# Forty expert tiles placed between the slots of the last two rounds, with the feed-forward part and the router in fp32

## The chip, the cores and the metric

The kernel runs on one core of a Trainium2 chip. The metric is the device time in microseconds (us), lower is better. Three runs of the kernel before took 2327.22, 2328.56 and 2332.91 us; their median is 2328.56 us. The profiled execution took 2332.13 us, of which the span from the first to the last instruction is 2330.4 us.

## The reference, cut to what matters

All arithmetic is on fp32 inputs. There are 128 sequences of 64 tokens with 128 features, so 8192 tokens.

```python
# block 1: cross-conditioned transformer block on layernorm(x)
h1 = adaln(x, t, ...);  x = mha(h1, h1, ...) + x          # 16 heads of 64
h2 = adaln(x, t, ...);  x = mha(h2, context, ...) + x
h3 = adaln(x, t, ...);  u = h3 @ w1 + b1                   # 128 -> 1024
a, gate = split(u);     x = (a * gelu(gate)) @ w2 + b2 + x # 512 -> 128
# block 2: mixture of experts on layernorm of the sum
q, k, v = split(layernorm(x) @ wqkv.T)                     # 3 x 8 columns
logits = einsum(softmax(q[:, None] * k), v)                # one per expert
top, idx = top_k(logits, 2); scores = softmax(top)
y = sum over the 2: scores * ((silu(x @ w1a.T) * (x @ w1g.T)) @ w2.T)   # 8 experts, hidden 352
out = x + y
```

## The kernel before, in words

**Chunks, rounds and slots.** The tokens are cut in NC = 16 chunks of CT = 512. `rounds` (L317) runs NC + 3 = 19 rounds, numbered 0 to 18: four written out, rounds 4 to 14 as a hardware loop, the last four written out. A round has four slots u = 0 to 3, and every engine has its own in-order program for a slot (`slot`: L742 on PE, L1067 on ACT, L1432 on DVE, L1675 on POOL). Slots 0 and 1 of round i hold the two halves of the first attention of chunk i, slots 2 and 3 the second attention of chunk i-1. Around these, stages of older chunks are hung in at fixed places (`STAGES`, L340, and the `hooks` tables): the feed-forward part of chunk i-2 begins in slot 2 and fills slot 3 (`glu_up` L695, `glu_down` L703, `glu_act` L1005, `glu_mul` L1297), the router of chunk i-3 lies in slots 1 to 3 (`router` L707, `place` L713, `top_first`, `top_second`, `counts`, `place_out` L1341 to L1373), and `scatter` (L1659) sends the rows of a routed chunk to the experts' regions in HBM. A stage waits on semaphores for the stage before it on another engine. In rounds 17 and 18 no attention is left: only the ends of chunks 14 and 15 run, one stage waiting for the other.

**Products.** Weights and activations of the keys, of the feed-forward part and of the router are kept as two fp32r numbers, a high and a low part. `mm3` (L263) makes a product of three fp32r matmuls; the line of the trace is L266. ACT writes the high part (`ln_hi` L996, `glu_split` L1015), DVE the low part (`ln_lo` L1244, `glu_split_lo` L1301). The value products (`project`, L676) are plain fp32 matmuls, which the trace shows as two records each.

**Experts.** After o_done of all chunks, SP loads the weights of the 8 experts (`load_experts` L429, in round 17, 17 DMAs), and `experts` (PE L725, ACT L1047) transposes them into WE in rounds 17 and 18, as `EXPERTS` (L288) says. The tables that tell each tile of 128 rows its place and its expert are made on DVE: `table_a` to `table_d` (L1388 to L1430), for the first group (chunks 0 to 11, 104 tiles) in slots 1 and 2 of round 17. `pads` (L1669) fills the rows' ends. After round 18, POOL clears two pads (L1700, L1702), and 144 tiles follow in bodies of TB = 8. For tile n PE issues `up(n)` (L866, L867), `turn_x(n+1)`, `turn_u(n-1)`, `down(n-2)` (`tiles_pe`, L886); ACT copies the turned x, does silu and scales the result; DVE does `copy_u(n-1)` and `gate_mul(n)` (L1495, L1489); POOL computes tags and scatters the result. `up` has two pairs of banks, so `up(n)` waits for the gate product of tile n-2:

```python
pe.wait_ge(sil_done, n - 1)
pe.wait_ge(u_done2, n - 1)
```

SP loads the rows of a body (`load_tiles` L499, 8 DMAs). The 40 tiles of the second group (chunks 12 to 15) run beside the last sum of the first group: after the 8 loads of a body SP stores three summed chunks and loads three (L547 to L552), DVE adds them (`combine` L1497).

Of the kernel before, what the change touches and what calls it, by code (L numbers as in the profile page):

```python
# [13 lines left out]
P = 128  # L14
# [3 lines left out]
def pixart_block_moe(nc, t_in, out):  # L18
# [57 lines left out]
    with ctx:  # L76
# [40 lines left out]
        rows = sb("rows", [P, 2, NT, RW])  # L117

        with ExitStack() as phase_a:
# [3 lines left out]
            Mw = [sa(f"M{a}", [P, 2, H, D], F32R) for a in range(2)]  # L123
            Vw = [sa(f"V{a}", [P, H, D]) for a in range(2)]
            W1 = sa("W1", [P, 2, 2 * DFF], F32R)
            W2 = sa("W2", [P, 2, FT, D], F32R)
            WR = sa("WR", [P, 2, 3 * E], F32R)
# [3 lines left out]
            with ExitStack() as working:  # L131
# [6 lines left out]
                hk = sw("hk", [P, 2, CT], F32R)  # L138
                hf = [sw(f"hf{k}", [P, CT]) for k in range(2)]
# [3 lines left out]
                x_in = sw("x_in", [P, NT, D])  # L143
                c_in = sw("c_in", [P, NT, D])
                h1 = sw("h1", [P, NT, D])
                mod = sw("mod", [P, NT, 2 * D])
                h3 = sw("h3", [P, 2, CT], F32R)
                tmp = sw("tmp", [P, NT, D])
                res = sw("res", [P, NT, D])
                gl = sw("gl", [P, 2, CT], F32R)  # L150
# [7 lines left out]
            with ExitStack() as staging:  # L158
# [4 lines left out]
                raw1 = sg("raw1", [P, 2 * DFF])  # L163
                raw2 = sg("raw2", [P, FT, D])
# [8 lines left out]
        with ExitStack() as phase_b:  # L173
            def sbb(name, shape, dt=F32):
                return sb(name, shape, dt, phase_b)
            WE = sbb("WE", [P, E, WS])
            skip = sbb("skip", [P, 6750])
            raw_1 = sbb("raw_1", [P, E, 6, P])
            raw_2 = sbb("raw_2", [P, E, F])
# [7 lines left out]
            TMX = TB * BODIES[0]  # L187
            tb1 = sbb("tb1", [P, E, CT * (GROUPS[0][1] - GROUPS[0][0]) // P])
            tb2 = sbb("tb2", [1, 2, TMX, E])
            tb3 = sbb("tb3", [1, 4, TMX])  # L190
            cb = [[sbb(f"cb{q}{k}", [P, NT * D]) for k in range(3)] for q in range(4)]
# [40 lines left out]
        hx_lo = [sem(f"hx_lo{k}") for k in range(4)]  # L232
# [3 lines left out]
        ff_done, gel, glu, glu_hi, glu_lo = sem("ff_done"), sem("gel"), sem("glu"), sem("glu_hi"), sem("glu_lo")  # L236
# [12 lines left out]
        ld_e, eu_pe, eu_act, w_pad = sem("ld_e"), sem("eu_pe"), sem("eu_act"), sem("w_pad")  # L249
# [6 lines left out]
        cb_sum, cb_done = sem("cb_sum"), [sem(f"cb_done{q}") for q in range(4)]  # L256
# [31 lines left out]
        EXPERTS = {(NC + 1, 2): (0, 2), (NC + 1, 3): (2, 5), (NC + 2, 0): (5, E)}  # L288
# [46 lines left out]
        def t_free(i, u, p):  # L335
# [5 lines left out]
                  ((2, 2, "back2", y2_done), (4, 3, "ln4", hx_lo[3]), (7, 3, "router", mix_cp)),  # L341
                  ((2, 2, "ln3", hx_lo[2]), (6, -1, "ln1", hx_lo[0])),
# [16 lines left out]
        def tmp_free(i, u):  # L359


            if u == 0 and ok(i - 3):
                return [(glu_lo, FT * (i - 2))]
            if u == 1 and ok(i - 3):
                return [(st_x1, 16 * (i - 2)), (nrm[3], i - 2)]
            if u == 2 and ok(i - 2):
                return [(st_u, 16 * (i - 1))]
            if u == 3 and ok(i - 2):
                return [(glu_lo, FT * (i - 2) + 1)]
# [10 lines left out]
        def _(sp):  # L380
# [9 lines left out]
            sp.dma_start(raw1[:], t_in["L0_xcond_ff_w1"]).then_inc(ld_m, 16)  # L390
            sp.dma_start(raw2[:], t_in["L0_xcond_ff_w2"].rearrange("(t p) n -> p t n", p=P)).then_inc(ld_m, 16)
# [4 lines left out]
            sp.wait_ge(su_act, NSU + 2)  # L396
            sp.wait_ge(su_dve, NSU + 2)
# [31 lines left out]
            def load_experts():  # L429

                sp.wait_ge(o_done, 4 * NC)
                for e in range(E):
                    sp.dma_start(raw_1[:, e, 0:5, :], t_in["L0_ffn_w1"][e, 0:5 * P, :].rearrange("(j p) n -> p j n", p=P)).then_inc(ld_e, 16)
                    sp.dma_start(raw_1[0:2 * F - 5 * P, e, 5, :], t_in["L0_ffn_w1"][e, 5 * P:2 * F, :]).then_inc(ld_e, 16)
                sp.dma_start(raw_2[:], t_in["L0_ffn_w2"].rearrange("e o f -> o e f")).then_inc(ld_e, 16)

            def round_(i):
# [15 lines left out]
                if isinstance(i, int) and i == NC + 1:  # L453
                    load_experts()
                if ok(i - 3):
                    sp.wait_ge(x1_done, i - 2)
                    sp.dma_start(x1_s[i - 3], tmp[:]).then_inc(st_x1, 16)

                if ok(i - 2):
                    if isinstance(i, int):  # L460
                        sp.wait_ge(st_y1, 16 * min(i, NC))
                    sp.dma_start(res[:], y1_s[i - 2]).then_inc(ld_y1, 16)
                    sp.wait_ge(y2_done, i - 1)
# [3 lines left out]
                if ok(i - 2):  # L467
                    sp.wait_ge(u_done, i - 1)
                    sp.dma_start(u_s[i - 2], tmp[:]).then_inc(st_u, 16)
                if ok(i):  # L470
# [28 lines left out]
            def load_tiles(d):  # L499

                row_regs = [sp.alloc_register(f"row{next(serial)}") for r in range(TB)]
                for k in range(TB // 4):
                    sp.reg_load(row_regs[4 * k:4 * k + 4], rowtab[0:1, 4 * k:4 * k + 4] if isinstance(d, int) and d == 0
                                else rowtab[0:1, bass.ds(TB * d + 4 * k, 4)])
                for r in range(TB):
                    if not first(d):
                        sp.wait_ge(y_cp, TB * d + r - TB + 1)
                        sp.wait_ge(tg_cp, TB * d + r - TB + 1)
                    at = sp.snap(row_regs[r], donate=True, min_val=0, max_val=rows_s.shape[0] - P)
                    sp.dma_start(xr[:, r, :], rows_s[bass.ds(at, P), :]).then_inc(xl[r], 16)  # L510
                for r in range(TB):
                    sp.free_register(row_regs[r])
# [9 lines left out]
            def store_cb(c, q, nth):  # L522

                sp.wait_ge(cb_done[q], nth)
# [6 lines left out]
            sp.wait_ge(tb_done, 1)  # L531
            sp.wait_ge(st_rows, 16 * 2 * NT * GROUPS[0][1])
            sp.wait_ge(st_pad, 16 * E)
            sp.wait_ge(st_dm, 16 * NG)
            sp.wait_ge(eu_pe, 3 * E)
            load_tiles(0)
            with sp.Fori(1, START[1]) as d:
# [9 lines left out]
            with sp.Fori(1, BODIES[1] - 1) as b:  # L547
                load_tiles(b + START[1])
                for q in range(3):
                    store_cb(3 * b - 3 + q, q, b)  # L550
                for q in range(3):
                    load_cb(3 * b + q, q, b)  # L552
            load_tiles(START[2] - 1)
            for q in range(3):
                store_cb(GROUPS[0][1] - 3 + q, q, BODIES[1] - 1)
# [3 lines left out]
            for q in range(4):  # L559
                store_cb(GROUPS[1][0] + q, q, 1 if q == 3 else BODIES[1])  # L560
# [5 lines left out]
        def _(pe):  # L566
# [128 lines left out]
            def glu_up(c, f):  # L695
# [3 lines left out]
                for bank, col in ((psS[0], f * P), (psS[1], DFF + f * P)):  # L699
                    mm = mm3(bank[:], lambda k: W1[:, k, col:col + P], lambda k: h3[:, k, :])  # L700
                mm.then_inc(ff_done, 1)

            def glu_down(c, f):  # L703
                pe.wait_ge(glu_lo, FT * c + f + 1)
                mm3(psM[:], lambda k: W2[:, k, f, :], lambda k: gl[:, k, :], first=f == 0, last=f == FT - 1).then_inc(f2_done, 1)
# [1062 lines left out]
```

## Time and profile before

| | |
|---|---|
| median of 3 runs | 2328.56 us |
| the profiled execution | 2332.13 us |
| its span | 2330.4 us |
| PE busy | 2128.4 us, 91% of the span |
| DVE, ACT, POOL busy | 54%, 55%, 35% |
| granted TensorE clock, mean of the span | 0.959 of full speed |

The table is of the whole span, and a share of busy time in it is a mean over stages with different limits. The stages are: set-up to about 55 us, the rounds until about 1937 us, the expert tiles until about 2311 us, then the sum of the last four chunks.

### The profile page before, as it was taken

The page shows a single profiled execution, that of the slowest core. Times are in us where ns is not written, and L with a number is a line of the kernel's source. Part 1 is how long each engine was busy: PE and PEld are TensorE (multiplying, and loading weights), DVE is VectorE, ACT ScalarE, POOL GpSimd, SP SyncE. Part 2 cuts the span into 40 slices and gives each one's busy share as a digit, 9 for nine tenths or more (in the row PEclk, how much of TensorE's full clock was granted, in tenths as well). Part 3 has the DMA queues.
Part 4 walks back from the last instruction along what each step waited for, and adds up shares of the span by engine and source line. Part 5 has one row for each costly group of instructions (what it writes and reads, how often), then busy time and mean ns, then how long its engine had stood idle before and what let it go on. Part 6 is the DMA issues. An engine that isn't in the chain of part 4 may idle for free. (4 is left out here: it accounts for less than half of the span.)

```text
span 2330.4 us, 39202 instructions
## 1 busy us (share of the span) xinstructions
PE 2128.4 (91%) x11308; PEld 1392.0 (60%) x11309; DVE 1267.6 (54%) x3228; ACT 1277.4 (55%) x2453; POOL 820.5 (35%) x1024
## 2 busy tenths in 40 slices
PE   4899999999999999999999999999998457998986
PEld 4555666666666666666666666666655235776764
DVE  3454656565666656565756565666555243444454
ACT  3565666565666666666666666666655133443432
POOL 1222323424332433333333424332323234445443
PEclk8999999999999999999999999999998668999998
DMA  4112212112122122121212112121111311221255
GB/s 126 41 28 50 50 41 50 51 47 63 38 58 55 45 57 61 46 50 46 50 49 51 46 51 63 40 55 50 55 38 36 103 32 42 54 56 53 72 171 164
DMA packets 145566, 135.93 MB, mean 58 GB/s; under 512 B 15562, under 2 KB 117482, under 8 KB 145451
## 3 DMA queue, kind: packets, MB, share of 16 engines
q1 hardware_dynamic: 136170, 116.42, 18.7%
q0 software_dynamic: 9280, 18.28, 2.3%
q8 instruction: 35, 0.57, 0.1%
q14 instruction: 81, 0.66, 0.1%
HBM read 90.82 MB, written 40.67 MB: 56 GB/s over the span
## 5 line engine op out<-in xcount | busy, mean ns | idle before, releaser
L1582 POOL TENSOR_TENSOR pr<-pr,sm 128x512 f32<-128x512 f32 x256 | 263.2, 1047 | 770.9 <-DVE sm L1198 770.9
L676 PE MATMUL ps<-tt,V 128*128 128x512 f32 x1024 | 503.7, 597 | 4.4 <-ACT tt L930 4.4
L930 ACT ACTIVATE kp<-ps 128x512 f32<-128x512 f32 x512 | 296.1, 600 | 201.1 <-PE ps L266 176.7
L1188 DVE TENSOR_REDUCE mx<-ps 128x8 f32<-128x512 f32 x256 | 176.9, 691 | 339.7 <-PE ps L629 336.5
L658 PE MATMUL ps<-pt,h_tm 64*128 64x256 f32 x2048 | 291.5, 404 | 2.1 <-ACT pt L930 2.1
L629 PE MATMUL ps<-kp,hf 128*64 128x256 f32 x2048 | 277.0, 392 | 5.6 <-ACT kp L930 2.8
L930 ACT ACTIVATE tt<-ps 128x512 f32<-128x512 f32 x512 | 274.1, 588 | 4.9 <-PE ps L658 4.9
L266 PE MATMUL ps<-hk,M 128*128 128x512 f32 x768 | 252.0, 451 | 27.0 <-DVE pr L1191 24.9
L266 PE MATMUL ps<-cT,M 128*128 128x512 f32 x768 | 267.5, 471 | 0.0
L676 PEld LDWEIGHTS ps<-tt,V 128*128 128x128 f32 x1024 | 184.5, 191 | 98.9 <-issue 71.7
L930 ACT ACTIVATE pt<-ps 128x512 f32<-128x512 f32 x256 | 153.6, 600 | 152.2 <-PE ps L641 149.9
L958 ACT ACTIVATE pr<-pr 128x512 f32<-128x512 f32 x256 | 162.0, 633 | 129.3 <-DVE pr L1191 127.6
L658 PEld LDWEIGHTS ps<-pt,h_tm 64*128 64x128 f32 x2048 | 176.8, 186 | 70.5 <-issue 52.2
L266 PEld LDWEIGHTS ps<-hk,M 128*128 128x128 f32 x768 | 144.4, 192 | 104.7 <-issue 73.4
L266 PEld LDWEIGHTS ps<-cT,M 128*128 128x128 f32 x768 | 142.3, 189 | 95.3 <-issue 76.0
L629 PEld LDWEIGHTS ps<-kp,hf 128*64 128x64 f32 x2048 | 124.6, 136 | 117.9 <-DVE pr L1191 60.8
L1495 DVE COPY uT<-ps 128x384 f32<-128x384 f32 x144 | 80.3, 558 | 201.2 <-PE ps L874 126.8
L1191 DVE TENSOR_TENSOR pr<-ps,mx 128x512 f32<-128x512 f32 x256 | 177.0, 692 | 8.7
L641 PEld LDWEIGHTS ps<-ident,pr 128*128 128x128 f32 x1024 | 113.6, 141 | 107.9 <-issue 82.1
L1713 POOL DMA_INDIRECT y_s<-yo,tg x144 | 144.7, 1005 | 77.2 <-POOL tg L1709 61.5
L641 PE MATMUL ps<-ident,pr 128*128 128x128 f32 x1024 | 164.1, 283 | 4.5 <-ACT kp L930 2.5
L1196 DVE TENSOR_REDUCE sm<-pr 128x8 f32<-128x512 f32 x256 | 167.7, 655 | 0.0
(219 smaller groups left out, 2993.1 us busy)
## 6 DMA issues: line engine op xcount, KB each, us to landing
mod<-emb_s SPq DMA_DIRECT2D x96, 256.0 KB, 4.3
xr<-rows_s SPq DMA_DIRECT2D x144, 66.0 KB
cb<-y_s SPq DMA_DIRECT2D x32, 256.0 KB, 5.7
x_in<-in_x_dram SPq DMA_DIRECT2D x16, 256.0 KB, 4.4
xn_s<-x_in SPq DMA_DIRECT2D x16, 256.0 KB, 2.1
h_tm<-h_tm SPq DMA_DIRECT2D x32, 128.0 KB
res<-xn_s SPq DMA_DIRECT2D x16, 256.0 KB, 2.8
c_in<-in_ctx_dram SPq DMA_DIRECT2D x16, 256.0 KB, 4.5
```

What stands on the lines that cost most here:

```text
L266: mm = nc.tensor.matmul(ps, w(i), m(j), start=(first and n == 0), stop=(last and n == 2))
L629: mm = nc.tensor.matmul(psS[p % 2][64 * s:64 * s + 64, half * HH * 64:(half + 1) * HH * 64].rearrange("p (h k) -> p h k", h=HH), hf[u // 2 ...
L641: mm = nc.tensor.transpose(psT[:, k * P:(k + 1) * P], pr[:, p, k * P:(k + 1) * P], ident[:])
L658: mm = nc.tensor.matmul(pst[par][:].rearrange("p (h r k) -> p h r k", h=4, r=2)[:, :, s, :], tm[rows, (par + s) % 2, p, :], pt[rows, p % 2 ...
L676: mm = nc.tensor.matmul(psO[:], Vw[a][:, g * HG + h, :], tt[:, h % 2, h // 2, :], start=(g == 0 and h == 0), stop=(g == 1 and h == HG - 1))
L930: return nc.scalar.activation(o, i, ACT.Copy)
L958: nc.scalar.activation(pr[:, p, :], pr[:, p, :], ACT.Exp, scale=SCALE).then_inc(exp_done, 1)
L1188: nc.vector.tensor_reduce(mx[:, p % 2, :], heads(psS[p % 2][:]), AX_X, ALU.max).then_inc(max_done, 1)
L1191: tensor(heads(pr[:, p, :]), heads(psS[p % 2][:]), mx[:, p % 2, :].unsqueeze(2).broadcast_to([P, HG, 64]), ALU.subtract).then_inc(sub_done, 1)
L1196: nc.vector.tensor_reduce(sm[:, p, :], heads(pr[:, p, :]), AX_X, ALU.add).then_inc(sum_done, 1)
L1582: tensor(v, v, sm[:, p, :].unsqueeze(2).broadcast_to([P, HG, 64]), ALU.mult).then_inc(prob_done, 1)
L1713: nc.gpsimd.indirect_dma_start(y2_s, bass.IndirectOffsetOnAxis(ap=tg[:, r:r + 1], axis=0), yo[:, r, :], None, bounds_check=bound, oob_is_e ...
```

## The change

- **Feed-forward part and router in fp32.** W1, W2, WR, h3 and gl hold one fp32 number each. `glu_up`, `glu_down` and `router` issue one fp32 matmul where `mm3` stood. `glu_split`, `glu_split_lo`, the low part of ln3 and ln4 and the splitting of W1 and W2 in the set-up are gone; gl is double-buffered, and the gelu writes to it directly.
- **Experts' weights earlier.** They are loaded at the end of round 15 and in round 16 through 4 buffers, and transposed in slot 0 of round 16, one expert after each head, through 2 banks. The table is made in slots 1 and 2 of round 16, the first 8 tiles' rows are loaded at its end, and `pads(0)` runs there. The memsets are on DVE in slot 3 of round 16.
- **Forty tiles early.** Every engine runs tiles 0 to 39 at the ends of seven slots, as `GAPS` says. These tiles use one pair of banks: `up(n)` waits for the gate product of tile n-1. From tile 41 on both pairs are used. SP's loads of their rows are put between its other transfers.
- **Stores and loads of the sums** in the second group stand after the 3rd, 6th and 8th row load of a body.

The diff, cut to its core:

```diff
+        GAPS = {(NC + 1, 0): (0, 4), (NC + 1, 1): (4, 12), (NC + 1, 2): (12, 16), (NC + 1, 3): (16, 20),
+                (NC + 2, 0): (20, 24), (NC + 2, 1): (24, 32), (NC + 2, 2): (32, 40)}
+        EARLY_TILES = 40
+        def alone(n):
+            return isinstance(n, int) and n <= EARLY_TILES
...
-            sp.wait_ge(su_act, NSU + 2)
-            sp.wait_ge(su_dve, NSU + 2)
+            sp.wait_ge(su_act, NSU)
+            sp.wait_ge(su_dve, NSU)
...
-                if isinstance(i, int) and i == NC + 1:
-                    load_experts()
+                if isinstance(i, int) and i == NC:
+                    load_experts(RAWS, E)
+                if isinstance(i, int) and i == NC + 2:
+                    load_some(18, 26)
...
+                if isinstance(i, int) and i == NC - 1:
+                    load_experts(0, RAWS)
+                if isinstance(i, int) and i == NC:
+                    first_tiles()
...
                 for r in range(TB):
+                    sp.dma_start(xr[:, r, :], load_tile(TB * d + r, regs[r])).then_inc(xl[r], 16)
+                    if then and r in (2, 5, 7):
+                        then((2, 5, 7).index(r))
...
-                load_tiles(b + START[1])
-                for q in range(3):
-                    store_cb(3 * b - 3 + q, q, b)
-                for q in range(3):
-                    load_cb(3 * b + q, q, b)
+                load_tiles(b + START[1], lambda q: sum_chunk(b, q))
...
                 for bank, col in ((psS[0], f * P), (psS[1], DFF + f * P)):
-                    mm = mm3(bank[:], lambda k: W1[:, k, col:col + P], lambda k: h3[:, k, :])
+                    mm = nc.tensor.matmul(bank[:], W1[:, col:col + P], h3[:], start=True, stop=True)
...
-                    mm = mm3(psM[:, t * 3 * E:(t + 1) * 3 * E], lambda k: h3[:, k, t * P:(t + 1) * P], lambda k: WR[:, k, :])
+                    mm = nc.tensor.matmul(psM[:, t * 3 * E:(t + 1) * 3 * E], h3[:, t * P:(t + 1) * P], WR[:], start=True, stop=True)
...
+            def up(n, r, v):
+                pe.wait_ge(xt_cp, n + 1)
+                if not (isinstance(n, int) and n < 2 - alone(n)):
+                    pe.wait_ge(sil_done, n - 1 + alone(n))
+                    pe.wait_ge(u_done2, n - 1 + alone(n))
+                b = 0 if alone(n) else r % 2
...
+            def gap(lo, hi):
+                if lo == 0:
+                    pe.wait_ge(tb_done, 1)
+                    pe.wait_ge(w_pad, 2)
+                    pe.wait_ge(eu_act, 3 * E)
+                    pe.wait_ge(o_out[1], NC)
+                    turn_x(0, 0, 1)
+                tiles_pe(lo, hi - lo)
...
+                    if isinstance(i, int) and (i, u) == (NC, 0):
+                        expert_turn(h)
...
-                if isinstance(i, int) and (i, u) in EXPERTS:
-                    experts(*EXPERTS[i, u])
+                if in_gap(i, u):
+                    gap(*GAPS[i, u])
...
-                if isinstance(i, int) and i == NC + 1 and u == 1:
+                if isinstance(i, int) and (i, u) == (NC, 1):
                     table_a(0)
                     table_b(0)
-                if isinstance(i, int) and i == NC + 1 and u == 2:
+                if isinstance(i, int) and (i, u) == (NC, 2):
                     table_c(0)
                     table_d(0)
...
-            with pe.Fori(1, START[1]) as d:
-                tiles_pe(d)
+            tiles_pe(EARLY_TILES, TB)
+            with pe.Fori(EARLY_TILES // TB + 1, START[1]) as d:
+                tiles_pe(TB * d, TB, body=d)
```

## Rows read from the trace of the kernel before

**Rows 1.** Windows by stage: window, then its length, busy of each engine.

```profile
core 0: us, PE busy (x) PEld busy (x) DVE busy (x) ACT busy (x) POOL busy (x), PEclk, DMA share, GB/s
1440.00:1549.20 109.20, 107.14 (x567) 66.98 (x565) 67.50 (x177) 69.04 (x124) 39.09 (x44) 1.00 0.20 51
1826.30:1937.80 111.50, 41.78 (x166) 30.98 (x166) 38.94 (x130) 27.69 (x58) 37.65 (x47) 0.60 0.25 73
1937.80:2034.60 96.80, 94.16 (x545) 72.63 (x546) 39.16 (x79) 40.77 (x119) 43.54 (x74) 0.97 0.19 50
```

**Rows 2.** Timeline of PE in slot 3 of one round: start, length, form, count.

```profile
1613.56 0.86 PE L266 MATMUL ps<-hk,M 128*128 128x512 f32 x3
1614.26 1.02 PE L676 MATMUL ps<-tt,V 128*128 128x512 f32 x2
...
1616.51 2.74 PE L676 MATMUL ps<-tt,V 128*128 128x512 f32 x6
1619.08 0.60 PE L641 MATMUL ps<-ident,pr 128*128 128x128 f32 x4
```

**Rows 3.** Timeline of PE: a router in fp32r, and a place in fp32.

```profile
901.50 1.40 PE L266 MATMUL ps<-WR,h 128*128 128x24 f32 x12
902.75 2.82 PE L676 MATMUL ps<-tt,V 128*128 128x512 f32 x6
...
1600.78 0.40 PE L722 MATMUL ps<-ms,tri 128*128 128x32 f32 x2
...
1601.24 1.64 PE L266 MATMUL ps<-h,W 128*128 128x512 f32 x6
```

**Rows 4.** Timelines of DVE and of SP's queue in the set-up.

```profile
35.55 0.29 DVE L1174 TENSOR_SCALAR emb<-ps 128x128 f32<-128x128 f32 x1 [0.96 <-ACT emb L930]
...
38.41 0.34 SPq L398 DMA_DIRECT2D emb_s<-emb  x1
```

**Rows 5.** Windows: table_a and table_b, table_c and table_d, one expert's transposes.

```profile
1849.50:1855.60 6.10, 2.39 (x11) 1.91 (x10) 5.76 (x14) 1.53 (x2) 4.53 (x4) 0.50 0.11 43
1866.70:1872.90 6.20, 1.88 (x8) 1.00 (x6) 5.82 (x12) 2.75 (x5) 4.98 (x5) 0.50 0.13 44
...
1891.80:1893.90 2.10, 1.45 (x9) 0.96 (x9) 0.00 (x0) 1.34 (x4) 1.64 (x2) 1.00 0.19 64
```

**Rows 6.** Timeline of DVE in slots 2 and 3 of round 16; brackets: idle before.

```profile
1751.87 0.69 DVE L1188 TENSOR_REDUCE mx<-ps 128x8 f32<-128x512 f32 x1 [1.30 <-PE ps L629]
...
1772.89 0.69 DVE L1188 TENSOR_REDUCE mx<-ps 128x8 f32<-128x512 f32 x1 [0.70 <-PE ps L629]
...
1776.95 0.69 DVE L1188 TENSOR_REDUCE mx<-ps 128x8 f32<-128x512 f32 x1 [2.65 <-PE ps L629]
```

**Rows 7.** Timeline of PE and ACT in rounds 17 and 18 and at tile 0.

```profile
1845.41 1.12 PE L683 MATMUL ps<-ident,rows 128*128 128x128 f32 x4 [18.44 <-DVE tmp L1270]
...
1936.67 0.45 PE L859 MATMUL ps<-ident,xr 128*128 128x128 f32 x1 [13.69 <-POOL ux L1702]
...
1941.01 1.28 ACT L1122 ACT_TABLE_LOAD   x1
```

**Rows 8.** Timeline of PE and DVE in the stage of the tiles.

```profile
2001.24 0.76 PE L866 MATMUL ps<-WE,xT 128*128 x2
2001.84 0.75 PE L867 MATMUL ps<-WE,xT 128*128 x2
...
2003.54 0.76 PE L866 MATMUL ps<-WE,xT 128*128 x2
...
2001.25 0.52 DVE L1489 TENSOR_TENSOR ux<-ps,sl 128x352 f32<-128x352 f32 x1
```

**Rows 9.** The chain that ended last, in the second group: start, length.

```profile
2245.04 0.85 PE ps L866 x2
2266.48 0.85 PE ps L866 x2
2288.31 1.54 PE ps L866 x2
```

More of the change, by code:

```diff
@@ L559, in _ @@
             for q in range(4):
[L560 removed]
+                store_cb(GROUPS[1][0] + q, q)
             for q in range(4):
@@ new lines, in _, with expert, turn_x @@
+            WEf = WE[:].rearrange("p e f -> p (e f)")
+            bA, bG, bX, bU, bY = (psum[3], psum[0]), (psum[4], psum[1]), psum[5], psum[6], (psum[7], psum[2])
+            kept = [pe.alloc_register(f"kept{r}") for r in range(2)]
+            def expert(reg):
+                return pe.snap(reg, donate=True, min_val=0, max_val=(E - 1) * WS)
+            def turn_x(n, r, nth):
+                pe.wait_ge(xl[r], 16 * nth)
+                if not first(n):
+                    pe.wait_ge(xt_cp, n)
+                nc.tensor.transpose(bX[:, 0:P], xr[:, r, 0:D], ident[:]).then_inc(xt_pe, 1)
@@ new lines, in turn_u, with down @@
+            def turn_u(n, r):
+                pe.wait_ge(u_done2, n + 1)
+                if not first(n):
+                    pe.wait_ge(ut_cp, n)
+                for k in range(3):
+                    mm = nc.tensor.transpose(bU[:, k * P:(k + 1) * P], ux[:, r % 2, k * P:(k + 1) * P], ident[:])
+                mm.then_inc(ut_pe, 1)
+            def down(n, r, v):
+                pe.wait_ge(ut_cp, n + 1)
+                if not (isinstance(n, int) and n < 2 - alone(n)):
+                    pe.wait_ge(y_cp, n - 1 + alone(n))
+                b = 0 if alone(n) else r % 2
+                for k in range(3):
+                    mm = nc.tensor.matmul(bY[b][:, 0:D], uT[:, r % 2, k * P:(k + 1) * P], WEf[:, bass.ds(v + 2 * F + k * P, P)],
+                                          start=k == 0, stop=k == 2)
+                mm.then_inc(y_pe, 1)
@@ new lines, in tiles_pe @@
+            def tiles_pe(n0, count, last=False, body=None):
+                regs = [pe.alloc_register(f"w{next(serial)}") for r in range(count)]
+                for k in range(0, count, 4):
+                    pe.reg_load(regs[k:k + 4], wtab[0:1, bass.ds(n0 + k, 4)] if not isinstance(n0, int) else wtab[0:1, n0 + k:n0 + k + 4])
+                vs = [expert(reg) for reg in regs]
+                r0 = n0 % TB if isinstance(n0, int) else 0
+                if not first(n0):
+                    earlier = [pe.snap(kept[k], min_val=0, max_val=(E - 1) * WS) for k in range(2)]
+                for k in range(count):
+                    n, r = n0 + k, (r0 + k) % TB
+                    up(n, r, vs[k])
+                    if not (last and k == count - 1):
+                        turn_x(n + 1, (r + 1) % TB, (n + 1) // TB + 1 if isinstance(n, int) else body + 1 + (k + 1) // TB)
+                    if not (first(n0) and k < 1):
+                        turn_u(n - 1, (r - 1) % TB)
+                    if not (first(n0) and k < 2):
+                        down(n - 2, (r - 2) % TB, vs[k - 2] if k >= 2 else earlier[k])
+                if last:
+                    turn_u(TILES - 1, TB - 1)
+                    for k in (2, 1):
+                        down(TILES - k, TB - k, vs[count - k])
+                else:
+                    for k in range(2):
+                        pe.reg_mov(kept[k], vs[count - 2 + k])
+                for reg in regs:
+                    pe.free_register(reg)
@@ L924, in _ @@
-            tiles_pe(START[2] - 1, last=True)
+                tiles_pe(TB * d, TB, body=d)
+            tiles_pe(TILES - TB, TB, last=True)
         @block.scalar
@@ L1102, in slot @@
                     out_attn(li - 1, 1)
-                if isinstance(i, int) and (i, u) in EXPERTS:
-                    experts(*EXPERTS[i, u])
+                if in_gap(i, u):
+                    gap(*GAPS[i, u])
             ln_hi(0, 0)
```

492 lines of the change are left out of this document (227 added, 265 removed).

## Prediction

> **What bounds the kernel now.** I read the windows by stage first. In a round of the loop PE is busy 107.1 of 109.2 us at full clock [rows 1]: the rounds are bound by PE's throughput, so every instruction time added there is paid. In rounds 17 and 18 PE is busy 41.8 of 111.5 us with a mean granted clock of 0.60; the first 40 tiles after them take 96.8 us with PE busy 94.2 [rows 1]. So the change moves work out of a full stage into a hollow one, and pays in another full one for it. The timelines then show what hollows the tail: one wait of 18.4 us, in which SP's 17 weight DMAs stand ahead of the y1 load, and one of 13.7 us for the last scatters and two memsets ahead of tile 0 [rows 7]. The rest are links between engines.
>
> **Part by part.**
>
> *fp32 in the rounds.* Three fp32r matmuls take 1614.26 - 1613.56 = 0.70 us, an fp32 product (1619.08 - 1616.51) / 3 = 0.857 us [rows 2]. A chunk has 12 such products (8 up, 4 down): 12 x 0.157 = 1.88 us. The feed-forward parts of chunks 0 to 14 lie in PE-bound rounds: 15 x 1.88 = 28.3 us. The router's 12 small matmuls take 1.25 us; two fp32 products of 32 columns take 0.46, so four of 24 columns about 0.92 [rows 3]: 14 x 0.33 = 4.6 us back. **+23.7 us.** The removed splits (ACT and DVE) lie beside PE and are costed at nothing: PE covers them. Without that cover DVE's six of a chunk, none shorter than the gate product's 0.52 us [rows 8], would be worth 3 us a round.
>
> *Set-up.* The store of emb waits for the splits of W1 and W2; emb itself is done at 35.84, the store starts at 38.41 [rows 4]. **-2.6 us.**
>
> *Transposes into round 16.* One expert takes PE 1.45 us busy within a cycle of 2.1 us [rows 5]. In slot 0 of round 16 a value product of 0.857 us can cover the wait for a bank, so I take 1.45 x 8 = **+11.6 us**. Bounds: 8 (nine transposes back to back, about 1 us an expert) and 8 x 2.1 = 17.
>
> *Tables into round 16.* They take 6.1 and 6.2 us of DVE [rows 5], now right ahead of the row maxima of slots 2 and 3. DVE's slack there is 1.3, 0.7 and 2.65 us [rows 6], and a removed low part ahead of each gives 0.7, an earlier first up product 0.7 more: 12.3 - 4.65 - 2.1 = **+5.5 us**. Behind the late maxima stand PE's third scores, then ACT's exp. Bounds 2 and 12. `pads(0)` on POOL costs nothing: POOL waits there for DVE. The last products of chunks 14 and 15 in fp32: **+1 us**. SP's four new groups of loads in round 16 stand ahead of the x1 store and the y1 load of chunk 14; PE's 11.6 us cover them; without that they would cost four expert cycles, 4 x 2.1 = 8 us.
>
> *Tail.* Before, from `back2` of chunk 15 to tile 40: 111.5 + 96.8 = 208.3 us [rows 1]. What replaces it:
>  - 40 tiles in one pair of banks. In the steady cycle `up` follows `up` after 2.30 us; the gate product of the tile whose `up` began at 2001.24 - 2.29 = 1998.95 ends at 2001.77, so with one bank pair the next `up` can start 2.82 us after the last, plus 0.1 us of signalling [rows 8]: 40 x 2.92 = 117 us.
>  - The links of the slots that stay. From 111.5 go the 18.4 us behind the weight DMAs, 13.7 + 1.1 us ahead of tile 0 (its scatters now run beside tiles 40 and on), 12.3 us of tables, about 8 us of transposes that stood in the chain (the part of 8 x 2.1 not lying beside the gelu chain, an estimate), 2 us of low parts: 56 left. The last tile's transposes and `down` (1.1 us) run beside each link of the seven slots: 48.
>  - Clock. After a wait PE is at times found at the lower of the clock's two levels (1.2 against 2.4 GHz): in the second group one body starts with 1.54 us in a line that has 0.85 in the bodies before [rows 9], and the tail's mean of 0.60 says that it was there for most of that time [rows 1]. Each of the 8 slots still has such a wait, in front of the first tile: 8 x 2.1 = 17 us, 2.1 being one tile and a half at 1.4 us extra (`up` takes 1.2 us at full clock, so as much again is lost, and 0.2 behind it). It is an estimate, between nothing and 4.
>  - Registers and a table load: a body costs (96.8 - 40 x 2.30) / 5 = 1.0 us over its tiles, of which about 0.4 per gap is uncovered: 3 us. The silu's table load, 1.28 us [rows 7], stands in the first tile's cycle of each gap, beside DVE's own backlog in four of seven: 1 us net.
>  Sum 186 us. **-22.3 us.** Bounds: 165 us for the new tail (no clock loss, registers or table load) and, with every tile at the lower level, rival 2's price and twice that.
>
> The page "ScalarE: Activation LUTs" of the Trainium skill (What ACT_TABLE_LOAD costs) gives 2.66 us for a switch of tables with its drain; the trace shows a load of 1.28. By the page the seven gaps would cost up to 10 us more.
>
> *Second group.* Bodies begin 21.4 and 21.8 us apart [rows 9] where 8 tiles and the loop need 8 x 2.30 + 0.7 = 19.1: 2.3 to 2.7 us lost in each of three bodies, and the last begins at the lower level, some 1.5 us more (1.4 us a tile, as above). SP's stores and loads in a row delay the next row loads; spread out, each block is a third as long, and a row has some 3 of its ring's 8 tiles of slack. **-9 us**, bounds -11 and 0.
>
> Sum: 23.7 - 2.6 + 11.6 + 5.5 + 1 - 22.3 - 9 = **+7.9 us**. Against the profiled execution (2332.1 us, its span 2330.4 and 1.7 us around it) that is 2340 us; the median of the three runs is 3.6 us lower, 2328.56, so I predict 2336 us. A measurement of this kernel tells 0.3% (7 us) from no change.
>
> **Rivals.**
> 1. *The tail keeps the full clock and the transposes hide* (faster). With a tile every 2.92 us PE is busy 2.29 / 2.92 = 78% in a gap, against 37% before. If that holds the clock and 3 us of transposes vanish: 8 - 17 - 3 = -12, 2317 us. For it: the steady rounds never leave the upper level in spite of a 2 us wait per round. Against: 0.60 in the tail now. It decides when fewer than three of the eight slots show the lower level. Chance 0.27.
> 2. *The serial tiles pull the clock down* (slower). If half of the 40 tiles run at the lower level, each takes about 4.7 us (2.92 plus 1.2 for `up` and 0.6 for transposing), so 20 x 1.8 = 36 us in place of 17: +27, 2355 us. It decides if the mean clock of the gaps is under 0.8. Chance 0.15. The page "TensorE: Matmul & The Clock Gate" of the Trainium skill (A second HAM failure mode: psum-queue depth-cycling) says that short idles between groups of matmuls which cycle through PSUM banks can make the clock swing between its levels. That is this mechanism; no row of before has such a pattern to show it.
> 3. *Rows come late.* SP loads rows for tiles 8 to 39 behind waits for chunk 15's stages, and its queue has no slack there. Two stops of a landing each and the links behind: +12, 2348 us. Against: each load is issued some 4 tiles before its use. Chance 0.08.
>
> **How the numbers follow.** The forecast has 0.50, with its own range 2322 to 2348 from the bounds of the transposes, tables, clock and second group taken together. Faster by over 7 us: rival 1, 0.27, and little of the forecast, 0.02. Within: 0.24 of the forecast. Slower: 0.24 of the forecast, rivals 2 and 3: 0.47. Range 2312 to 2358.
>
> **What would show it.** A round of 110.7 us instead of 109.2; L695's products as two records of fp32, 0.857 us apart. No DVE work under L1247 for ln3 and ln4. Slot 0 of round 16 about 28 us instead of 16.5. No 18 us wait ahead of `ln4` of chunk 14. 186 us from `back2` of chunk 15 to tile 40, tiles in gaps 2.9 us apart. Body starts of the second group 19.1 us apart. A round that isn't longer would make the prediction wrong in its first step; a tail under 170 or over 205 us in its main one.

## The result and the profile after

The kernel after takes 2349.11 us (median of 7 runs) against 2328.56 us: a ratio of 1.0096 with a 95% interval of 1.0082 to 1.0111, so 19 to 26 us more. Slower was forecast, and the time lies in the range, but the point (2336) was 13 us short. The profiled execution of after took 2349.75 us, its span is 2348.0 us, 17.6 more than before's 2330.4.

The windows of after by stage (columns as in [rows 1]): a round; slot 0 of round 16 with the transposes; the first gap (tiles 0 to 3); from `back2` of chunk 15 to tile 40; the body of tile 40; the body of tile 48.

```profile
core 0: us, PE busy (x) PEld busy (x) DVE busy (x) ACT busy (x) POOL busy (x), PEclk, DMA share, GB/s
1398.60:1509.70 111.10, 109.05 (x549) 64.82 (x548) 62.38 (x169) 66.09 (x117) 38.03 (x43) 0.99 0.19 50
1756.70:1781.70 25.00, 22.36 (x113) 13.87 (x109) 4.31 (x18) 14.22 (x31) 1.88 (x2) 0.93 0.44 127
1867.00:1884.90 17.90, 11.92 (x44) 7.59 (x43) 2.95 (x6) 5.25 (x12) 2.86 (x7) 0.81 0.05 15
1884.90:2050.10 165.20, 120.25 (x578) 84.59 (x576) 58.55 (x172) 55.55 (x134) 62.22 (x98) 0.92 0.14 40
2050.10:2079.50 29.40, 23.59 (x112) 17.80 (x112) 8.26 (x18) 9.10 (x25) 16.19 (x23) 0.79 0.17 49
2079.50:2098.60 19.10, 18.60 (x113) 14.64 (x113) 7.97 (x17) 8.05 (x25) 9.39 (x16) 1.00 0.22 57
```

A round takes 111.1 us in place of 109.2. The tail runs at a higher clock: 0.91 from the last value product of slot 0 of round 17 to tile 40, where before had 0.77 over the same work, its 40 tiles included (the 0.60 of [rows 1] is without them). The surprise is the fifth row: one body of 8 tiles takes 29.4 us, the next 19.1.

Where the 17.6 us come from, by marks that both traces have. The shift at a mark is its time after, less its time before:

| stretch | shift gained in it, us |
|---|---|
| to the first product of the keys (54.75, now 52.34) | -2.4 |
| to `place` in round 15 (1709.85, now 1732.02) | +24.6 |
| to the keys of slot 2 of round 16 (1742.52, now 1781.67) | +17.0 |
| to `place` in round 16 (1786.70, now 1830.74) | +4.9 |
| to the last value product of slot 0 of round 17 (1824.88, now 1867.02) | -1.9 |
| to `up` of tile 40 (2034.60, now 2050.15) | -26.6 |
| to `up` of tile 104, the second group (2198.43, now 2225.58) | +11.6 |
| to the last scatter of results (2312.38, now 2330.07) | -9.5 |
| to the end of the span | -0.1 |

**In the rounds.** PE in slot 3 of two rounds of after, each behind the same wait of 2.06 us (bracket: idle time before, and what ended it):

```profile
1063.81 1.63 PE L268 MATMUL ps<-hk,M 128*128 128x512 f32 x6 [2.06 <-DVE pr L1236]
1065.34 0.40 PE L757 MATMUL ps<-ms,tri 128*128 128x32 f32 x2
...
1174.19 2.19 PE L268 MATMUL ps<-hk,M 128*128 128x512 f32 x6 [2.06 <-DVE pr L1236]
1176.17 0.47 PE L757 MATMUL ps<-ms,tri 128*128 128x32 f32 x2
1176.45 0.61 PE L758 MATMUL ps<-mc,allone 128*128 128x32 f32 x2
1176.88 1.87 PE L735 MATMUL ps<-h,W 128*128 128x512 f32 x2
```

The same six products take 1.63 and 2.19 us: in the second round PE is at the lower of its two levels (1.2 GHz, against 2.4) for some 3 us. The windows over the two places (columns as above):

```profile
1063.50:1067.50 4.00, 3.69 (x15) 2.36 (x15) 3.83 (x10) 3.88 (x7) 3.02 (x4) 1.00 0.00 0
1174.50:1178.50 4.00, 4.00 (x12) 2.82 (x11) 3.04 (x11) 3.54 (x7) 3.21 (x4) 0.57 0.00 0
```

This happens in 7 of the 12 rounds from the `place` at 397.3 us to that of round 15, and in two of before. One of those two, at 506 us, lasts twice as long and makes its round 112.1 us, 3.1 more than its neighbours.

**In slot 0 of round 16.** PE at the first two experts' transposes, with one row of ACT, and PE further on:

```profile
1758.91 0.33 PE L781 MATMUL ps<-ident,raw 128*128 128x128 f32 x1
1758.58 2.06 ACT L986 ACTIVATE tt<-ps 128x512 f32<-128x512 f32 x4 [1.68 <-PE ps L693]
1761.19 0.33 PE L784 MATMUL ps<-ident,raw 128*128 128x128 f32 x1 [1.95 <-ACT WE L986]
...
1761.61 0.63 PE L776 MATMUL ps<-ident,raw 128*128 128x128 f32 x4
1762.10 0.47 PE L779 MATMUL ps<-ident,raw 128*128 128x128 f32 x1
...
1766.24 0.27 PE L779 MATMUL ps<-ident,raw 128*128 128x128 f32 x1
```

The first expert waits 1.95 us for its bank, because ACT has four attention copies (2.06 us) to make ahead of the copy that frees the bank; then PE is at the lower level (a transpose takes 0.47 where a later one takes 0.27).

**In the gaps.** PE at two tiles of the gap of slot 1 of round 17, then ACT's copy of the turned x and silu, and DVE's gate product, between them:

```profile
1898.44 0.85 PE L807 MATMUL ps<-WE,xT 128*128 x2 [0.60 <-DVE ux L1477]
1899.13 0.75 PE L808 MATMUL ps<-WE,xT 128*128 x2
1899.73 0.27 PE L799 MATMUL ps<-ident,xr 128*128 128x128 f32 x1
1899.84 0.49 PE L815 MATMUL ps<-ident,ux 128*128 128x128 f32 x3
1900.16 0.83 PE L824 MATMUL ps<-WE,uT 128*128 x6
1901.60 0.85 PE L807 MATMUL ps<-WE,xT 128*128 x2 [0.60 <-DVE ux L1477]
1900.04 0.28 ACT L986 ACTIVATE xT<-ps 128x128 f32<-128x128 f32 x1 [1.78 <-PE ps L799]
1900.21 0.46 ACT L1123 ACTIVATE sl<-ps 128x352 f32<-128x352 f32 x1
1900.84 0.51 DVE L1477 TENSOR_TENSOR ux<-ps,sl 128x352 f32<-128x352 f32 x1
```

A tile every 3.15 us, not 2.92: [rows 8] gave 2.82 plus one signal, but silu starts behind ACT's copy of the turned x. From the end of silu to the gate product pass 0.17 us, and from the gate product's end to the next `up` 0.25 us.

**At tile 40.** The chain of work that ended last, then PE and ACT, then POOL's timeline, over the same 10 us ("remote": the profile knows no releaser):

```profile
2056.89 0.46 ACT sl L1123
2057.35 3.59 another core or an unknown queue
...
2060.99 4.22 another core or an unknown queue
...
2065.23 0.29 ACT xT L986
2065.64 1.54 PE ps L807 x2
```

```profile
2058.70 0.27 PE L799 MATMUL ps<-ident,xr 128*128 128x128 f32 x1
2060.96 0.37 ACT L1129 ACTIVATE yo<-ps,xr 128x128 f32<-128x128 f32 x1 [3.62 <-remote]
2065.23 0.28 ACT L986 ACTIVATE xT<-ps 128x128 f32<-128x128 f32 x1 [3.90 <-remote]
```

```profile
2051.13 0.98 POOL L1712 DMA_INDIRECT rows_s<-rows,ridx  x1 [0.49 <-issue]
2052.41 0.96 POOL L1712 DMA_INDIRECT rows_s<-rows,ridx  x1 [0.30 <-issue]
...
2059.99 0.96 POOL L1712 DMA_INDIRECT rows_s<-rows,ridx  x1 [0.30 <-issue]
```

While POOL issues the eight row scatters of chunk 15, one every 1.26 us, and in the 4 us behind them ACT and DVE wait for products that PE's records show as issued by 2059.1: 3.6 and 4.2 us, and PE restarts at the lower level. The first of these waits ends 0.01 us behind POOL's last scatter of the eight. The profile does not name what holds them. It is no row that comes late: the loads of tiles 41 to 45 were issued between 2032 and 2046, and PE had transposed the rows of tile 43 at 2058.70. The pads of the second group, also eight in a row, do the same to the body of tile 80 in both kernels (30.1 us before, 31.3 after).

### The profile page after: what moved, and what is told of

Same layout as the page of the kernel before. It is cut to its first block and busy times, and to the rows that moved or that the text cites. A ratio compares the mean times of both kernels' runs of the same rounds, so it can differ in the third digit from the quotient of the medians.

```text
span 2348.0 us, 38251 instructions
## 1 busy us (share of the span) xinstructions
PE 2168.0 (92%) x11052; PEld 1357.1 (58%) x11053; DVE 1203.8 (51%) x3132; ACT 1243.0 (53%) x2384; POOL 818.9 (35%) x1022
## 5 line engine op out<-in xcount | busy, mean ns | idle before, releaser
L268 PE MATMUL ps<-hk,M 128*128 128x512 f32 x768 | 278.6, 486 | 27.0 <-DVE pr L1236 24.8
L664 PE MATMUL ps<-kp,hf 128*64 128x256 f32 x2048 | 279.8, 395 | 13.1 <-DVE pr L1236 10.1
L268 PE MATMUL ps<-cT,M 128*128 128x512 f32 x768 | 274.7, 481 | 0.0
```

The lines of the kernel that those rows point to most:

```text
L268: mm = nc.tensor.matmul(ps, w(i), m(j), start=(first and n == 0), stop=(last and n == 2))
L664: mm = nc.tensor.matmul(psS[p % 2][64 * s:64 * s + 64, half * HH * 64:(half + 1) * HH * 64].rearrange("p (h k) -> p h k", h=HH), hf[u // 2 ...
```

## The experiments

The ratios are to the kernel before, run on the same chip each time; its medians there were 2324 to 2329 us, so medians of different rows are not compared. The last column is the stretch from the last value product of slot 0 of round 17 to `up` of tile 48 in the profile, which holds the tail and 48 tiles. b_spread, b_sums and b_both leave it as it is in before, and their 226.9 to 228.3 us beside 228.7 show how far it moves by itself.

| kernel | median, us | ratio, interval | against before, us | stretch, us |
|---|---|---|---|---|
| before | 2328.56 | 1 | 0 | 228.7 |
| after | 2349.11 | 1.0096, 1.0082 to 1.0111 | +22 | 212.5 |
| b_fp32 | 2340.31 | 1.0068, 1.005 to 1.0085 | +16 | 224.4 |
| b_spread | 2321.25 | 0.9985, 0.9975 to 0.9995 | -3 | 228.3 |
| b_sums | 2316.22 | 0.9972, 0.9959 to 0.9986 | -7 | 226.9 |
| a_spread | 2333.13 | 1.0036, 1.0017 to 1.0055 | +8 | 204.3 |
| a_split | 2322.46 | 0.9978, 0.9964 to 0.9992 | -5 | 190.1 |
| a_e32 | 2341.78 | 1.0068, 1.0048 to 1.0088 | +16 | 205.1 |
| a_all | 2312.58 | 0.993, 0.9917 to 0.9944 | -16 | 182.9 |
| a_e8 | 2334.2 | 1.0035, 1.0021 to 1.005 | +8 | 196.9 |
| c_e8 | 2315.69 | 0.9964, 0.9952 to 0.9977 | -8 | 190.5 |
| b_both | 2315.4 | 0.9943, 0.993 to 0.9957 | -13 | 227.0 |
| b_load | 2301.63 | 0.9904, 0.9882 to 0.9925 | -22 | 219.4 |
| b_best | 2295.1 | 0.9874, 0.9853 to 0.9896 | -29 | 218.8 |

### The fp32 products alone: b_fp32

```diff
-                    mm = mm3(bank[:], lambda k: W1[:, k, col:col + P], lambda k: h3[:, k, :])
+                    mm = nc.tensor.matmul(bank[:], W1[:, col:col + P], h3[:], start=True, stop=True)
...
-                mm3(psM[:], lambda k: W2[:, k, f, :], lambda k: gl[:, k, :], first=f == 0, last=f == FT - 1).then_inc(f2_done, 1)
+                nc.tensor.matmul(psM[:], W2[:, f, :], gl[:, f % 2, :], start=f == 0, stop=f == FT - 1).then_inc(f2_done, 1)
```

The router and all splits go likewise.

> The kernel before with the feed-forward part and the router in fp32 and nothing else. My theory, corrected by the profile after: the fp32 products cost 1.55 us a round by their durations, and about 0.3 us a round more because PE is found at the lower clock level behind the 2.06 us wait of slot 3; so a round of 110.8 to 111.2 us against 109.02, and 24 to 27 us in all, less 2.6 us of set-up and some 2 us in the tail (no low parts of ln3 and ln4): +20 to +23 us. Rival: the lower level in slot 3 comes from something else of the change, and the products cost only their durations: rounds of 110.6 us, +17 to +19 us, and no lower level in slot 3 in more rounds than the one or two of before.

`place` comes 110.4 to 112.0 us apart, 111.1 on average, and PE is at the lower level in slot 3 in 6 of the 12 rounds. So the lower level comes with this edit, not with the rest of the change. Whether the fp32 products do it or the changed length of a round, it doesn't tell. The total, +16 us (12 to 20), is below the 20 to 23 expected: the rounds came out as expected (+20.0 us up to `place` in round 15), and the profile then loses over half of it again in the tail and the second group, which isn't placed.

### POOL's bursts: a_spread and b_spread

```diff
+                    if extra and r % 2:
+                        extra[r // 2]()
...
-            pads(1)
-            with pool.Fori(START[1] - 3, START[2] - 1) as d:
+            tiles_pool(START[1] - 3, extra=[lambda e=e: pads(1, e, e + 1) for e in range(4)])
+            tiles_pool(START[1] - 2, extra=[lambda e=e: pads(1, e, e + 1) for e in range(4, 8)])
+            with pool.Fori(START[1] - 1, START[2] - 1) as d:
```

In a_spread the eight row scatters of chunk 15 are put into the bodies of tiles 40 and 48 in the same way.

> The kernel after, with the 8 row scatters of chunk 15 issued one by one behind every second tile of the bodies of tiles 40 and 48, and the 8 pads of the second group likewise behind every second tile of the bodies of tiles 80 and 88. In the profile after, the body of tile 40 takes 29.4 us and that of tile 80 31.3 us, where others take 19.0: while POOL issues 8 indirect DMAs in a row (1.26 us each), PE's products are told of as done up to 6 us late. Theory A (the burst itself stalls the tiles): without bursts these bodies take 19 to 21 us, and the kernel becomes 16 to 22 us faster than after, about 2327 to 2333 us. Theory B (POOL's time is what is missing, 10.1 us for 8 of them): with 4 more issues of 1.26 us in each of four bodies each of these takes 5 us longer, and the time stays at about 2349. Theory C (the stall is that of entering a body written out or a loop, at tiles 40 and 80): both long bodies stay at 29 and 31 us.

> The kernel before, with the 8 pads of the second group one by one behind every second tile of the bodies of tiles 80 and 88. Theory A (the burst stalls the tiles): the body of tile 80 takes 19 to 20 us in place of 30.1, and the kernel becomes 9 to 11 us faster than before, about 2318 us. Theory B (POOL's time is missing) and theory C (the entry of new code): no change within 2 us.

Windows of a_spread over the bodies of tiles 40 and 80:

```profile
core 0: us, PE busy (x) PEld busy (x) DVE busy (x) ACT busy (x) POOL busy (x), PEclk, DMA share, GB/s
2047.80:2071.10 23.30, 21.68 (x112) 16.46 (x112) 8.27 (x17) 9.13 (x25) 11.12 (x18) 0.88 0.16 47
2150.50:2170.40 19.90, 18.95 (x112) 14.67 (x112) 8.93 (x21) 7.57 (x24) 11.34 (x18) 1.00 0.21 57
```

29.4 became 23.3 and 31.3 became 19.9, and the kernel is 14 us faster than after, where 16 to 22 were expected. The same eight DMAs, one per second tile, cost little: the burst is what stalls, not POOL's sum of work nor the entry into new code. In the body of tile 40 no wait of PE over 0.6 us is left behind its first product, but it still starts at the lower level (clock 0.88). And theory B holds in part. In b_spread the body of tile 80 falls from 30.1 to 20.1 us, while those of tiles 88 and 96 grow from 19.0 to 21.7 and 20.7, so the profile gains 6 us and the timing 3, of the 9 to 11 expected. What the burst holds up inside the chip stays open.

### The order of the sums: b_sums

```diff
+                    if then and r in (2, 5, 7):
+                        then((2, 5, 7).index(r))
...
-                load_tiles(b + START[1])
-                for q in range(3):
-                    store_cb(3 * b - 3 + q, q, b)
-                for q in range(3):
-                    load_cb(3 * b + q, q, b)
+                load_tiles(b + START[1], both)
```

> The kernel before, with the stores and loads of the summed chunks put behind the 3rd, 6th and 8th row load of a body, and nothing else. From the profiles: from the first body of the second group to the last scatter of results before takes 111.0 us and after 100.6. If the order of SP's queue alone does it: -9 to -11 us, about 2318 us, with body starts 19.4 to 21 us apart. Rival: the gain came from elsewhere (the clock, or the phase in which the group is entered), and it is under 3 us.

The bodies of the second group start 22.8, 20.9, 19.6 and 19.1 us apart (before: 23.1, 23.5, 21.4, 21.8). The order of SP's queue makes this gain: from tile 104 to the last scatter it is 9.0 us in the profile. The timing's 7 us are less than the 9 to 11 expected, with an upper end of 9.5.

### The wait inside up: a_split

```diff
                     pe.wait_ge(sil_done, n - 1 + alone(n))
-                    pe.wait_ge(u_done2, n - 1 + alone(n))
                 b = 0 if alone(n) else r % 2
                 nc.tensor.matmul(bA[b][:, 0:F], xT[:, r % 2, :], WEf[:, bass.ds(v, F)], start=True, stop=True)
+                if not (isinstance(n, int) and n < 2 - alone(n)):
+                    pe.wait_ge(u_done2, n - 1 + alone(n))
```

> The kernel after, with the wait for the gate product of tile n-1 put between the two products of up(n) instead of ahead of both: the first product needs only the bank that the silu of tile n-1 has read. In the gaps of after a tile comes every 3.15 us: up 1.2, the copy of the turned x ahead of the silu, silu 0.46, the gate product 0.52 behind it, and PE waits 0.60 us for the last. With the wait moved, PE has 2.3 us of work of its own per tile and the gate product lies beside the first product: a tile every 2.3 to 2.45 us. If the gaps' time stands in the chain in full (theory): 40 x 0.7 to 0.8 = 28 to 34 us less, but not below what the stages' own links take: 20 to 34 us faster than after. Rival: tiles in the gaps mostly cover waits of the stages, so that a shorter tile opens these waits again: under 10 us faster.

PE of a_split in the same gap:

```profile
1891.55 0.85 PE L806 MATMUL ps<-WE,xT 128*128 x2
1892.24 0.76 PE L809 MATMUL ps<-WE,xT 128*128 x2
...
1894.01 0.85 PE L806 MATMUL ps<-WE,xT 128*128 x2
1894.70 0.76 PE L809 MATMUL ps<-WE,xT 128*128 x2
...
1896.48 0.85 PE L806 MATMUL ps<-WE,xT 128*128 x2
```

A tile every 2.46 us and no wait ahead of it. The ratio falls from 1.0096 to 0.9978, 27 us, where 40 x 0.69 = 28. That the two agree is in part luck: up to tile 40 the stretch became 22.9 us shorter, and the rest of the profile's 27.5 us lies outside it (2.1 ahead, 2.5 behind), where the moved wait doesn't act. So some four fifths of the tiles' extra time stood in the chain, and the one line moved makes the change faster than before.

### What the early tiles are worth: a_e32, a_e8, a_all and c_e8

```diff
-        GAPS = {(NC + 1, 0): (0, 4), (NC + 1, 1): (4, 12), (NC + 1, 2): (12, 16), (NC + 1, 3): (16, 20),
-                (NC + 2, 0): (20, 24), (NC + 2, 1): (24, 32), (NC + 2, 2): (32, 40)}
-        EARLY_TILES = 40
+        GAPS = {(NC + 1, 0): (0, 4), (NC + 2, 2): (4, 8)}
+        EARLY_TILES = 8
```

This is a_e8; a_e32 drops the last gap alone. a_all is after with the bursts spread, the wait moved and `expert_turn` one head later; c_e8 is a_all with 8 early tiles.

> The kernel after, with 32 tiles early in place of 40: the gap of slot 2 of round 18 (tiles 32 to 39) is gone, and these 8 tiles run in a body with both pairs of banks. If a gap's tiles stand in the chain in full: 8 x 3.15 + 0.4 = 25.6 us go and 19 us come: 6 to 7 us faster than after. Rival (the change's own idea: tiles cover the links between the stages): the links of slots 2 and 3 of round 18 grow by some 8 to 12 us when nothing covers them, and it is 2 to 6 us slower than after.

> The kernel after with three edits: the bursts of POOL spread, the wait inside up moved, and the transposes of the experts begun one head later in slot 0 of round 16 (behind the copies of the attention that ACT has to make first, where PE waits 1.95 us and then runs 1.9 us at the lower level). Spreading alone gave 14 us, the wait 20 to 34 by its expectation, the transposes 3 to 4: in all 37 to 50 us faster than after, 2299 to 2312 us, a ratio to before of 0.989 to 0.995, faster than both kernels. If the gaps only cover waits (rival of the wait's edit): 20 us faster than after, about 2328, level with before.

> The kernel of the run a_all (after with POOL's bursts spread, the wait inside up moved and the transposes one head later), but with 8 early tiles in place of 40: 4 in slot 0 of round 17 and 4 in slot 2 of round 18; the other 32 run in bodies. It asks what interleaving is worth by itself, apart from what the change took out of the tail. With the wait moved, an early tile takes about 2.4 us, as a tile of a body does, so the tiles' own time is the same either way. If the early tiles cover nothing (they come behind a slot's work and stand in the chain in full, as the 7 us of a_e32 suggest): c_e8 is level with a_all or up to 8 us faster (fewer starts at the lower clock level). If they cover the links: in a_e32 the place product waited 9.2 us where it had waited 2.7, so some 6 us for each of five gaps, up to 30 us slower than a_all, about 2330 to 2342.

> The kernel after with 8 early tiles (4 in slot 0 of round 17, 4 in slot 2 of round 18) in place of 40, and no other edit; 32 tiles run in bodies with both pairs of banks. In the runs a_all and c_e8, where a tile waits only half as long for its banks, the time from the last value product of slot 0 of round 17 to tile 40 is 159.0 us with 40 early tiles and 171.6 with 8: interleaving gives 12.6 us there. With the tiles as the change has them, 3.15 us each, 32 x 0.75 = 24 us of that is lost again. Theory: a_e8 takes about 171 us there and is 9 to 14 us faster than after, 2333 to 2338 us: the interleaving as written loses time, and the gain of the tail comes from what was cleared out of it. Rival: the longer tiles overlap with the stages' waits, so that their extra 0.75 us costs nothing: a_e8 is level with after or slower.

PE's waits in the tail of a_e32, the two largest groups (total, times, longest). The first are the tiles' waits for a bank, the second is one wait ahead of the last `place`:

```profile
PE ps L807 <- DVE ux L1477: 18.8, 22, 2.9
PE ps L756 <- DVE mc L1398: 9.2, 1, 9.2
```

Tiles do cover links: without the last gap that wait is 9.2 us in place of 2.7. But 8 tiles at 3.15 us cost more than they cover, and a_e32 is 7 us faster than after. The stretch in windows, one row from each kernel: after, a_e8, c_e8 and a_all, in this order:

```profile
1867.00:2079.50 212.50, 155.77 (x732) 109.98 (x730) 69.76 (x194) 69.90 (x171) 81.27 (x128) 0.90 0.14 39
1867.10:2064.00 196.90, 149.21 (x732) 107.71 (x730) 70.13 (x194) 67.74 (x169) 81.12 (x128) 0.86 0.15 42
1864.40:2054.90 190.50, 145.93 (x733) 104.64 (x731) 70.33 (x194) 67.39 (x169) 81.70 (x128) 0.87 0.15 43
1871.60:2054.50 182.90, 149.47 (x733) 103.12 (x731) 69.80 (x194) 70.03 (x171) 76.93 (x124) 0.92 0.16 44
```

Before has 228.7 us for it. With only 8 early tiles it is 196.9. So 32 us of gain come without the other 32 tiles: from what was cleared out of the tail (weights, transposes, tables, memsets), and from whatever the 8 tiles still placed early give, which no run tells apart. Round 16 pays 17.0 and 4.9 us for it. Interleaving 32 more tiles as the change does gives 15.6 us of it back (212.5; timed: 1.0096 against 1.0035, 14 us). With the wait moved, interleaving is worth 7.6 us (190.5 against 182.9; timed: 0.9964 against 0.993, 8 us, with 4 us either way). That lies between c_e8's two expectations: the tiles do cover links, but far less than 6 us a gap. The stretch of c_e8 also holds all eight spread scatters of POOL, that of a_all four; the timing holds all in both. a_all beats both kernels, as expected (0.989 to 0.995), though its profiled execution (2322 us) was the slowest of its six, with one round of 114.5 us. Its third edit did nothing: PE waits 2.1 us for the first expert's bank one head later too.

### The old kernel mended: b_both, b_load and b_best

```diff
+                    sp.dma_start(raw_2[:], t_in["L0_ffn_w2"].rearrange("e o f -> o e f")).then_inc(ld_e[0], 16)
+                for e in range(*((0, 2), (2, 5), (5, E))[k]):
...
                     sp.dma_start(res[:], y1_s[i - 2]).then_inc(ld_y1, 16)
+                    if isinstance(i, int) and i == NC + 1:
+                        load_experts(1)
```

> The kernel before with both small edits: the pads of the second group spread over two bodies, and the stores and loads of the sums spread over a body. Alone they gave ratios of 0.9985 and 0.9972 to before. If they add up: 0.996 (0.995 to 0.997), some 10 us faster than before. If the one eats the other (POOL's extra issues delay the rows of the bodies that follow): 0.997 to 0.998.

> The kernel of b_both (before with pads and sums spread), with the experts' weights in three parts in SP's queue: experts 0 and 1 and the second weights where all stood, experts 2 to 4 behind the load of y1 of chunk 14, experts 5 to 7 behind its load of x. In before PE waits 18.4 us for y1, which lands behind 17 weight DMAs. If that wait is what the queue's order makes: it falls to 5 to 9 us, and the kernel becomes 8 to 13 us faster than b_both, a ratio to before of 0.989 to 0.991. Rival: the loads only move, and the x load and the transposes of slot 3 and slot 0 wait for them instead: under 4 us.

> The kernel of b_load with the router alone in fp32 (the feed-forward part stays in three fp32r products). The router's 12 small products take 1.25 us a round in before and 0.80 us in after, so 0.45 us x 15 = 5 to 7 us less, and no low part of ln4 (2 us in the tail): 6 to 9 us faster than b_load. If fp32 in a round lowers the clock whatever its size: level with b_load or slower.

PE's waits in the tail of b_load:

```profile
PE ps L866 <- POOL ux L1709: 13.7, 1, 13.7
PE ps L689 <- DVE tmp L1277: 10.1, 1, 10.1
```

The two small edits add up (0.9943, where their product is 0.9957). Thirds of the weight loads take the wait of 18.4 us of [rows 7] (18.9 in b_both) to 10.1 us, not to the 5 to 9 expected, and give 9 us. b_best, with the router alone in fp32 (its own fp32 copy of the turned rows, no low part of ln4), is the fastest of all, 29 us under before; of its 7 us over b_load none lies in the rounds. PE in slot 3 of two rounds of b_best:

```profile
1052.09 1.64 PE L268 MATMUL ps<-hk,M 128*128 128x512 f32 x6 [2.07 <-DVE pr L1200]
...
1160.68 2.90 PE L268 MATMUL ps<-hk,M 128*128 128x512 f32 x6 [2.06 <-DVE pr L1200]
1163.38 0.47 PE L730 MATMUL ps<-ms,tri 128*128 128x32 f32 x2
```

Its rounds take 108.7 and 109.7 us in turn, where b_load's take 109.03 with one of 110.2. An undisturbed round is 0.3 us shorter (the router's products take 0.81 us where b_load's take 1.26), and each second round loses 1.0 us at the lower level: nothing is left of the gain. Here the feed-forward part is not in fp32 and the round is shorter, not longer, and the dips come all the same. So they don't ask for longer rounds; what decides in which round they come stays open. The 7 us meet the 6 to 9 expected by luck, for the shorter rounds, most of what was expected, gave nothing. The profile shows 4 us less span, 2 of it in the second group; the rest of the 7 us is within the intervals and not placed.

## Why the prediction was right in sign and short in size

- **fp32 in the rounds, +23.7: the price was right, a term was missing.** The shortest round is 110.4 us against 109.02: +1.4, predicted 1.55. The router was priced 0.1 us too dear: its four fp32 products take 0.80 us in after, not 0.92. But 12 rounds grew by 22.0 us in all, as several lose about 1 us at the lower level, and before's own two dips hide some 4 us more of it. That PE can meet the lower level behind a wait was used for the tail; in the rounds the 2.06 us wait was taken as harmless ("the steady rounds never leave the upper level"), though before's trace has those two dips. Up to `place` in round 15 it is 24.6 us, where the products alone (13 chunks at 1.88 - 0.33) make 20. b_fp32 shows that the dips come with this part of the change, b_best that they don't need longer rounds.
- **Set-up, -2.6:** -2.4.
- **Transposes, +11.6: mis-sized, +14.6.** Of the 17.0 us of that stretch 2.4 come ahead of the first transpose, in the rest of slot 3 of round 15 (fp32 products and the lower level). Slot 0 itself takes 31.0 us in place of 16.5, and 28 were predicted. Eight times 1.57 us (1.45 and a short wait for a bank) is 12.6; the other 2 are the wait of 1.95 us and the lower level behind it, which the prediction's bound of 17 held but its value did not.
- **Tables, +5.5:** +4.9, as a wait of 5.82 and one of 2.47 us ahead of the third scores.
- **Tail, -22.3: -26.6 by its own marks, and then 10.4 us back.** The wording "186 us from `back2`" was careless: the first four tiles now stand ahead of `back2`, from which it takes 165.2 us. The comparable figure is 208.3 - 26.6 = 182. The step that failed is "13.7 + 1.1 us ahead of tile 0 (its scatters now run beside tiles 40 and on)". They run beside them and stall them: the body of tile 40 takes 29.4 us in place of 19.0, and a_spread takes 6 of these 10 us away. Why they stall is open. The trace of before had the same stall at tile 80 (30.1 us, [rows 1] ends at tile 40); the prediction did not ask why. Two sizes inside the tail were off: the tile (3.15 us, not 2.92: 9 us) and, the other way, the links and the clock, which together took about 13 us less than allowed (40 x 3.15 = 126 of the 182 us are tiles, 56 are left where 69 were allowed). That the tail came near its forecast is so partly luck.
- **Second group, -9:** -9.5, with bodies 21.0, 20.7, 19.8 and 19.4 us apart.
- **The rivals.** Rival 1 asked for fewer than three of eight slots with the lower level, and six show it (only the gaps of tiles 12 to 15 and 20 to 23 have clock 1.00). Rival 2 asked for a mean clock under 0.8, and it is 0.91: a gap with PE idle 0.60 us per tile of 3.15 ran at the upper level. Rival 3 did not come: no tile waited for a row. The page "TensorE: Matmul & The Clock Gate" of the Trainium skill (A second HAM failure mode: psum-queue depth-cycling) had spoken for rival 2; these rows do not bear it out, as the lower level stands in the first tiles of a gap and not between its steady ones.
- ScalarE's table load took 1.28 us in the gaps again, and the silu behind it started at most 0.02 us after its end. The page "ScalarE: Activation LUTs" of the Trainium skill (What ACT_TABLE_LOAD costs) gives about 1283 ns for the load itself, with which the trace agrees, and a drain on top that makes it 2.66 us; the trace shows no such drain.

The sum: -2.4 + 24.6 + 17.0 + 4.9 - 1.9 - 26.6 + 11.6 - 9.5 - 0.1 = +17.6 us, against +7.9. Against the forecast, the marks up to round 17 lie 4 us higher (42.1 for 38.2), the tail 5 us lower (-26.6 for -21.3 with the last fp32 products), the second group 0.5 us lower; what is left is the 11.6 us between tiles 40 and 104, of which 10.4 are the stall. The forecast had nothing for it.

## What to carry to other kernels

Work put between the stages of a hollow tail must be priced by its period there, with the banks and waits that it has in that place: split each wait so that an instruction waits only for what it needs, since a tile that waited 0.7 us too long lost here all that interleaving had gained. Before moving such work in, clear out what stands in front of the tail's loads: that gave most here, beside 8 early tiles. No run has the interleaving without the fp32 products. And where one engine issues many indirect DMAs in a row, spread them, and look for bodies of a loop that take longer than their neighbours in the trace of the kernel that you start from.

## What was not expected of the hardware

- Eight indirect DMAs issued in a row by POOL (1.26 us each) cost the tiles beside them 10 to 12 us, with ACT and DVE waiting for products long issued; one per second tile costs 1 to 4 us a body. The cause is open.
- Leaving 0.45 us of products out of a PE-bound round (b_best) did not shorten it on average: every second round lost 1.0 us at the lower level behind the same 2.06 us wait that other rounds pass at the upper one.
